# Routed expert blocks: weights copied by DMA, odd chunks' high parts cast on ScalarE, 71 blocks

## What was changed

The copies of the weights of a block's expert (`w1s`, `w2s`) move from ACT to DMAs that SP issues, from SBUF to SBUF. The biases of the up product travel with `w1s`; the bias of the down product is read in place. For odd chunks the cast to the high part is made by ACT behind its Gelu, and DVE keeps the subtraction; for even chunks DVE still makes both. SP's order of loads is new. The number of blocks goes from 72 to 71, the most that the padded lists can need.

```diff
-BLOCKS = 2 * TOKENS // BLOCK + E1
+BLOCKS = (2 * TOKENS + E1 * (BLOCK - 1)) // BLOCK
...
-        WB = take(E1, 4, FK * D, dt=F32R)
+        ROWW = EW + FK
+        WB = take(E1, 2 * ROWW, dt=F32R)
...
+                sp.dma_start(WB[:, :, EW:EW + FK].bitcast(F32),
+                             ffn1[:, (E1 + 1) * EW:FFN1_COLS].rearrange("p (a b) -> p a b", b=FK + 1)[:, 0:E1, 0:FK])\
+                    .then_inc(s_bias, 16)
...
-        w1s = [take(2, FK * D, dt=F32R) for _ in range(2)]
-        w2s = [take(2, FK * D, dt=F32R) for _ in range(2)]
-        b1s = [take(FK) for _ in range(2)]
-        b2s = [take(1) for _ in range(2)]
+        w1s = [take(1, ROWW, dt=F32R) for _ in range(2)]
+        w2s = [take(1, EW, dt=F32R) for _ in range(2)]
+        b1s = [w[:, 0, EW:ROWW].bitcast(F32) for w in w1s]
...
@@ SP
-                with sp.Fori(0, BLOCKS // 2) as q:
-                    load(q, 0)
-                    load(q, 1)
+                def load_w1(q, v):
+                    n, u = q * 2 + v, v % 2
+                    last = q * (2 * FK) + ((v - 2) * FK + FK - 1)
+                    e = expert_of(n)
+                    sp.wait_ge(up_done.sem, up_done.done(last))
+                    sp.wait_ge(gelu_ready.sem, gelu_ready.done(last))
+                    sp.dma_start(w1s[u].bitcast(F32), WB[:, bass.ds(e, 1), 0:ROWW].bitcast(F32)).then_inc(w1_loaded[u], 16)
+
+                def load_w2(q, v):
+                    n, u = q * 2 + v, v % 2
+                    e = expert_of(n)
+                    sp.wait_ge(down_done.sem, down_done.done(q * (2 * FK) + ((v - 2) * FK + FK - 1)))
+                    sp.dma_start(w2s[u].bitcast(F32), WB[:, bass.ds(e, 1), ROWW:ROWW + EW].bitcast(F32))\
+                        .then_inc(w2_loaded[u], 16)
+
+                load_rows(0, 0)
+                load_w1(0, 0)
+                load_rows(0, 1)
+                load_w2(0, 0)
+                load_w1(0, 1)
+                load_rows(0, 2)
+                with sp.Fori(0, (BLOCKS - 3) // 2) as q:
+                    for u in range(2):
+                        load_w2(q, u + 1)
+                        load_w1(q, u + 2)
+                        load_rows(q, u + 3)
...
@@ ACT
-                def take_w1(q, u):
...
-                def take_w2(q, v):
...
                     nc.scalar.activation(gf[k % 2], psU[k][:, :], ACT.Gelu, bias=b1s[u][:, k:k + 1])\
                         .then_inc(gelu_ready.sem, 1)
+                    if k % 2:
+                        act.wait_ge(gelu_ready.sem, gelu_ready.done(m))
+                        act.wait_ge(down_done.sem, down_done.done(m - FK))
+                        nc.scalar.copy(gs[k][0], gf[k % 2]).then_inc(ghigh_act.sem, 1)
...
-                    nc.scalar.activation(yT[u], psO[u][:, :], ACT.Identity, bias=b2s[u]).then_inc(y_ready.sem, 1)
+                    nc.scalar.activation(yT[u], psO[u][:, :], ACT.Identity, bias=biases[:, bass.ds(e, 1), FK])\
+                        .then_inc(y_ready.sem, 1)
...
@@ DVE
                 def split(q, v, k):
                     m = q * (2 * FK) + (v * FK + k)
-                    dve.wait_ge(gelu_ready.sem, gelu_ready.done(m))
-                    dve.wait_ge(down_done.sem, down_done.done(m - FK))
-                    nc.vector.tensor_copy(gs[k][0], gf[k % 2]).then_inc(ghigh_ready.sem, 1)
-                    dve.wait_ge(ghigh_ready.sem, ghigh_ready.done(m))
+                    half = q * FK + (v * (FK // 2) + k // 2)
+                    if k % 2 == 0:
+                        dve.wait_ge(gelu_ready.sem, gelu_ready.done(m))
+                        dve.wait_ge(down_done.sem, down_done.done(m - FK))
+                        nc.vector.tensor_copy(gs[k][0], gf[k % 2]).then_inc(ghigh_dve.sem, 1)
+                        dve.wait_ge(ghigh_dve.sem, ghigh_dve.done(half))
+                    else:
+                        dve.wait_ge(ghigh_act.sem, ghigh_act.done(half))
                     nc.vector.tensor_tensor(gs[k][1], gf[k % 2], gs[k][0].bitcast(F32), ALU.subtract)\
                         .then_inc(split_ready.sem, 1)
```

More of the change, by code:

```diff
@@ L1631, in parts @@
             def parts(e):
-                w = WB[:, e] if e < E1 else WS
-                return w.rearrange("p (l h) c -> p l h c", h=2)
+                if e == E1:
+                    return WS.rearrange("p (l h) c -> p l h c", h=2)
+                return WB[:, e, :].rearrange("p (l c) -> p l c", l=2)[:, :, 0:EW].rearrange("p l (h c) -> p l h c", h=2)
             @block.sync
@@ L1642, in _ @@
                     sp.dma_start(raw[:, e % 2, :], ffn1[:, e * EW:(e + 1) * EW]).then_inc(s_raw[e % 2], 16)
-                sp.wait_ge(s_bias, 16)
+                sp.wait_ge(s_bias, 32)
             @block.vector
@@ L2021, in over_blocks @@
                 body(it + 1, 0)
-            for n in range(BLOCKS - 3, BLOCKS):
+            for n in range(1 + 2 * ((BLOCKS - 4) // 2), BLOCKS):
                 body(n // 2, n % 2, at=n)
@@ L2036, in build @@
             low_ready = steps("b_low_ready", 2)
-            w1_ready = steps("b_w1_ready", 2)
-            w2_ready = steps("b_w2_ready", 2)
+            w1_loaded = [sem(f"b_w1_loaded{u}") for u in range(2)]
+            w2_loaded = [sem(f"b_w2_loaded{u}") for u in range(2)]
+            ghigh_dve = steps("b_ghigh_dve", FK)
+            ghigh_act = steps("b_ghigh_act", FK)
             up_done = steps("b_up_done", 2 * FK)
             gelu_ready = steps("b_gelu_ready", 2 * FK)
-            ghigh_ready = steps("b_ghigh_ready", 2 * FK)
             split_ready = steps("b_split_ready", 2 * FK)
@@ L2055, in _, with expert_of, load_rows @@
             def _(sp):
-                def load(q, u, d=0):
-                    n = q * 2 + u + d
+                def expert_of(n):
+                    return nc.sync.value_load(owner[0:1, bass.ds(n, 1)], min_val=0, max_val=E1 - 1)
+                def load_rows(q, v):
+                    n, u = q * 2 + v, v % 2
                     sp.wait_ge(t_done.sem, t_done.done(n - 2))
@@ L2061, in load @@
                         .then_inc(loaded[u], 16)
-                with sp.Fori(0, BLOCKS // 2) as q:
-                    load(q, 0)
-                    load(q, 1)
+                def load_w1(q, v):
[6 more added lines that the diff above has]
+                def load_w2(q, v):
+                    n, u = q * 2 + v, v % 2
+                    e = expert_of(n)
[8 more added lines that the diff above has]
+                load_rows(0, 2)
+                assert (BLOCKS - 3) % 2 == 0
+                with sp.Fori(0, (BLOCKS - 3) // 2) as q:
[3 more added lines that the diff above has]
+                        load_rows(q, u + 3)
+                load_w2(0, BLOCKS - 2)
+                load_w1(0, BLOCKS - 1)
+                load_w2(0, BLOCKS - 1)
             @block.gpsimd
@@ L2111, in up @@
                         pe.wait_ge(low_ready.sem, low_ready.done(q * 2 + v))
-                        pe.wait_ge(w1_ready.sem, w1_ready.done(q * 2 + v))
+                        pe.wait_ge(w1_loaded[u], q * 16 + (v // 2 * 16 + 16))
                     pe.wait_ge(gelu_ready.sem, gelu_ready.done(m - FK))
-                    product(psU[k][:, :], w1s[u][:, 0, chunk(k)], w1s[u][:, 1, chunk(k)], xT[u][0], xT[u][1], True, True)\
+                    product(psU[k][:, :], w1s[u][:, 0, chunk(k)], w1s[u][:, 0, chunk(FK + k)], xT[u][0], xT[u][1], True, True)\
                         .then_inc(up_done.sem, 1)
@@ L2120, in down @@
                     if k == 0:
-                        pe.wait_ge(w2_ready.sem, w2_ready.done(n))
+                        pe.wait_ge(w2_loaded[u], q * 16 + 16)
                         pe.wait_ge(y_ready.sem, y_ready.done(n - 2))
                     pe.wait_ge(split_ready.sem, split_ready.done(m))
-                    product(psO[u][:, :], w2s[u][:, 0, chunk(k)], w2s[u][:, 1, chunk(k)], gs[k][0], gs[k][1],
+                    product(psO[u][:, :], w2s[u][:, 0, chunk(k)], w2s[u][:, 0, chunk(FK + k)], gs[k][0], gs[k][1],
                             k == 0, k == FK - 1).then_inc(down_done.sem, 1)
@@ L2155, in _ @@
             def _(act):
-                for s in (high_ready, w1_ready, w2_ready, gelu_ready, y_ready):
+                for s in (high_ready, gelu_ready, ghigh_act, y_ready):
                     s.open(act)
@@ L2189, in gelu @@
                     if k == 0:
-                        act.wait_ge(w1_ready.sem, w1_ready.done(q * 2 + v))
+                        act.wait_ge(w1_loaded[u], q * 16 + (v // 2 * 16 + 16))
                     act.wait_ge(up_done.sem, up_done.done(m))
@@ L2198, in output @@
                     n = q * 2 + v
-                    act.wait_ge(w2_ready.sem, w2_ready.done(n))
+                    e = expert_of(n)
                     act.wait_ge(down_done.sem, down_done.done(q * (2 * FK) + (v * FK + FK - 1)))
                     act.wait_ge(yt_done.sem, yt_done.done(n - 2))
-                    nc.scalar.activation(yT[u], psO[u][:, :], ACT.Identity, bias=b2s[u]).then_inc(y_ready.sem, 1)
```

(11 more changed lines are left out.)

## The computation

```python
def _L1_ffn_ref(x, Wr, W1s, b1s, W2s, b2s, W1p, b1p, W2p, b2p):
    B, S, D, F, E, K = (8, 1024, 128, 512, 8, 2)
    gelu = lambda t: jax.nn.gelu(t, approximate=False)
    shared = gelu(x @ W1s + b1s) @ W2s + b2s
    rw = jax.nn.softmax(x @ Wr, axis=-1)
    topw, topi = jax.lax.top_k(rw, K)
    topw = topw / jnp.sum(topw, axis=-1, keepdims=True)
    mask = jnp.sum(jax.nn.one_hot(topi, E, dtype=topw.dtype) * topw[..., None], axis=-2)
    h = gelu(jnp.einsum('bsd,edf->bsef', x, W1p) + b1p)
    priv = jnp.einsum('bsef,efd->bsed', h, W2p) + b2p
    routed = jnp.einsum('bsed,bse->bsd', priv, mask)
    return shared + routed
...
    x = x + _L1_ffn_ref(_layernorm(x, axis=-1), ...)
    return x
```

## Baseline

| What | Value |
|---|---|
| measured time, median of 3 runs | 2774.22 us (2773.47 to 2779.99) |
| the profiled execution's own time | 2773.19 us |
| span of the profile | 2771.3 us |
| mean granted TensorE clock | 0.914 of full speed |
| busy share of the span | PE 83%, DVE 76%, ACT 62%, POOL 32% |
| Gelu of the routed blocks (L2193) | 288 instructions, first at 2204.8 us, last at 2679.5 us |

### Profiler output for the unedited kernel

How to read it: one execution, slowest core, us unless ns; L and a number is a source line. 1 busy time by engine, 2 the same in 40 slices (tenths; PEclk the granted TensorE clock), 3 DMA queues, 4 the chain that set the end, 5 groups by cost and what they waited for, 6 DMA issues and landing times. The chain is left out here.

```text
span 2771.3 us, 49358 instructions
## 1 busy us (share of the span) xinstructions
PE 2302.1 (83%) x11756; PEld 1840.5 (66%) x11756; DVE 2116.0 (76%) x4626; ACT 1713.6 (62%) x2956; POOL 897.8 (32%) x792
## 2 busy tenths in 40 slices
PE   3997987799999898789898985727777799999970
PEld 3995964577777697567887763315556577777750
DVE  7666965577777787877787889666666699999968
ACT  1552333688888645877787873413333488888865
POOL 0000000577777400000000003127777456666650
PEclk9997998899999999999999995858788899999985
DMA  3000000344434392000000001001111122222229
GB/s 141 0 0 1 0 19 0 94 114 113 113 113 112 101 224 67 0 0 0 0 0 1 0 1 55 14 15 52 50 52 51 47 76 82 78 83 78 79 63 364
DMA packets 135028, 169.93 MB, mean 61 GB/s; under 512 B 15872, under 2 KB 90624, under 8 KB 133696
## 3 DMA queue, kind: packets, MB, share of 16 engines
q1 hardware_dynamic: 112960, 124.73, 16.2%
q0 software_dynamic: 17408, 36.21, 3.9%
q10 hardware_dynamic: 4608, 8.39, 0.8%
HBM read 104.84 MB, written 64.42 MB: 61 GB/s over the span
## 5 line engine op out<-in xcount | busy, mean ns | idle before, releaser
L253 PE MATMUL bank<-t 128*128 128x512 f32 (+1 forms) x2232 | 911.9, 409 | 95.9 <-DVE t L1502 69.7
L255 PE MATMUL bank<-t 128*128 128x512 f32 (+1 forms) x2232 | 869.0, 389 | 0.0
L254 PE MATMUL bank<-t 128*128 128x512 f32 (+1 forms) x2232 | 868.9, 389 | 0.0
L253 PEld LDWEIGHTS bank<-t 128*128 128x128 f32 x2232 | 432.9, 194 | 238.8 <-issue 92.0
L255 PEld LDWEIGHTS bank<-t 128*128 128x128 f32 x2232 | 431.0, 193 | 85.2
L254 PEld LDWEIGHTS bank<-t 128*128 128x128 f32 x2232 | 433.6, 194 | 65.9
L2073 POOL DMA_INDIRECT outs_scratch<-t x288 | 293.1, 1018 | 214.8 <-DMA outs_scratch<-t 109.7
L1469 ACT ACTIVATE t<-bank,t 128x512 f32<-128x512 f32 (+1 forms) x504 | 295.1, 640 | 89.7 <-PE bank L255 67.2
L1838 POOL DMA_INDIRECT rows_scratch<-t x256 | 258.4, 1009 | 190.3 <-DVE t L1875 108.6
L1137 POOL TENSOR_TENSOR t<-t 128x512 fp32r<-128x512 f32 x192 | 260.9, 1365 | 132.7 <-ACT t L1091 132.7
L1670 POOL CAST t<-t 128x1024 fp32r<-128x1024 f32 x9 | 9.4, 1041 | 761.1 <-DMA t<-ffn_dram 760.8
(11 more groups left out here) (253 smaller groups left out, 3946.6 us busy)
## 6 DMA issues: line engine op xcount, KB each, us to landing
t<-mask_scratch SPq DMA_DIRECT2D x192, 256.0 KB, 3.3
rows_scratch<-fill SPq DMA_DIRECT2D x72, 264.0 KB, 5.5
t<-rows_scratch SPq DMA_DIRECT2D x72, 264.0 KB, 2.9
t<-outs_scratch SPq DMA_DIRECT2D x32, 512.0 KB, 10.6
X<-xT_dram SPq DMA_DIRECT2D x8, 1024.0 KB, 14.1
out_dram<-X ACTq DMA_DIRECT2D x32, 256.0 KB, 8.1
t<-ffn_dram SPq DMA_DIRECT2D x9, 512.0 KB, 3.5
outs_scratch<-t POOLq DMA_INDIRECT x288, 2.2
```

The costliest lines, as they stand in the source:

```text
L253: nc.tensor.matmul(dst, w_low, x_high, start=start, stop=False)
L254: nc.tensor.matmul(dst, w_high, x_low, start=False, stop=False)
L255: return nc.tensor.matmul(dst, w_high, x_high, start=False, stop=stop)
```

## Timing with the edit

Run time went up by 0.71%.

The changed kernel takes 2793.19 us (median of 6 runs, 2790.76 to 2807.35), against 2774.62 us before (6 runs, 2773.47 to 2779.99). The ratio is 1.0071, with a 95% interval of 1.0049 to 1.0093: slower by 0.7%, where 2755 us had been forecast.

The account below looks back on a forecast made before the run. The prediction took VectorE to pace the routed stage before and TensorE to limit it after; 17 us from TensorE's gaps plus 6.6 us for one block less, minus 4 us of costs, gave about 20 us: 2755 us, range 2747 to 2767 us.

Parts of the forecast that it names:

- stay off the path: Routed stage: two 512 KB DMAs a block replace ScalarE's weight copies, land in about 3.5 us, with roughly 6.5 us until needed.
- the longer hand-over from ScalarE to VectorE: Routed stage: gaps left by longer hand-overs from ScalarE to VectorE were forecast to cost some 3 us in all.
- VectorE sets the pace: Routed stage before the change: VectorE, almost without waits, sets the block period of about 6.65 us.
- TensorE's one pause a block: Before a weight load at 2407.42, right after VectorE's subtraction ends at 2407.40: TensorE lags about 0.24 us once a block.
- up to 0.24 us: Routed stage: once TensorE is the limit, each block gives back at most this, at most 17 us over 71 blocks.
- TensorE's own work: Routed stage: without its gap TensorE's block takes about 6.4 us, so TensorE becomes the limit after the change.
- The block less: Routed stage: running one block fewer was forecast to save another 6.6 us.
- The 1 us for a later start: Start of the routed stage: a cost of 1 us because the first weights now come by DMA.
- The sum of 20 us: Whole kernel: forecast gain of about 20 us, from 17 + 6.6 - 4.
- The other side: Routed stage: copies land late behind row loads and scatters, TensorE waits 0.4 us a block, 28 us in all, 2779 us.

## Looking back

### Why the prediction was wrong

**The main cause.** The prediction said that two DMAs of 512 KB a block replace ScalarE's weight copies and stay off the path, since each lands in 3.5 us and has 6.5 us, "though the row loads and scatters share their engines". The first half is right: they land in 3.2 and 3.4 us, and TensorE's long waits are for something else. The second half is where it failed. The copies raise the traffic of the routed stage from 80 to 225 GB/s, and the landing of a block's fourth scatter goes from 2.24 to 3.04 us. GpSimd waits for that landing in every block before it frees the buffer of row ids; VectorE, in order, waits for GpSimd (49 us of 350, where it was nothing), so it frees the buffer of the rows late; the row load, 2.9 us, is issued late; and TensorE, which had rows about 1 us ahead, starts each transpose 0.12 us after they land. Blocks come every 7.06 us and not 6.66. With the copies cut to 64 of some 1024 values per partition (the products then use mostly the first two blocks' weights) and everything else of the change in place, the kernel took 2756.3 us, 37 us less than the changed kernel's 2793.2 us. With whole copies and GpSimd's wait moved behind the next scatter it took 2769.2 us, 24 us less, at the same slow landing; with small copies that move gave nothing (2756.6 us). So with casts on ScalarE the copies' bytes cost 37 us, and 24 us of that go through GpSimd's wait.

A hint stood in the trace before the change. There the third scatter of a block starts 0.1 us after the row load of 264 KB is issued, and landed 2.9 us after its start, where the second and the fourth took 2.2 us (means over 53 blocks). So another transfer beside a scatter may delay its landing, though the fourth, 1.4 us behind the load's issue, was not delayed and no run tries this alone. The wait for the landing was in the code, with time to spare.

The Trainium skill, on the page "Perfetto Trace Analysis", section "DMA Instruction — SWDGE (GPSIMD)", says that the profiled interval of such a scatter ends when its descriptors are made, not when data has moved. The trace agrees: the instruction takes 0.96 us, and the landing is over 2.24 us after its start. The prediction asked when its own copies land and never when the scatters do.

The Trainium skill, "DMA: Bandwidth & Descriptors", section "Queues, rings and completion order", says that each DMA engine takes turns between the queues that have work, a packet at a time. That would let 4 KB rows of the copies hold up a scatter; the trace shows the delay, and no run here shows the turns, so how the bytes delay a landing stays open.

**The casts on ScalarE.** The prediction allowed 3 us for the longer hand-over from ScalarE to VectorE. With all casts back on VectorE the kernel took 2775.4 us in place of 2793.2, and with the wait moved as well 2754.1 in place of 2769.2. So under whole copies the casts cost 18 and 15 us. Under small copies the kernel with casts on ScalarE ran at 2756.3 us, 2 us above the best kernel with the casts on VectorE, and no such cost is left. A reading that fits, in ScalarE's timeline of the changed kernel (L2210 is the Gelu, L2223 the output of the block before):

```profile
2408.18 0.69 ACT L2210 ACTIVATE t<-bank,t 128x512 f32<-128x512 f32 x1 [0.79 <-PE bank L255]
2408.97 0.62 ACT L2215 CAST t<-t 128x512 fp32r<-128x512 f32 x1
2410.03 0.69 ACT L2223 ACTIVATE t<-bank,t 128x512 f32<-128x512 f32 x1 [0.45 <-issue]
2410.62 1.40 ACT L2210 ACTIVATE t<-bank,t 128x512 f32<-128x512 f32 x2
```

ScalarE, in order, now puts a cast of 0.62 us beside the output (0.69 us), which stood there before too, ahead of the Gelu that VectorE needs before it frees the buffer of the rows. That eats the time by which the rows were early. With whole copies, the wait moved and the casts on ScalarE, TensorE stood before the transposes in 22 of 52 blocks, 0.23 us a block on average, which is nearly the whole distance between the periods of 6.73 and 6.49 us; with the casts on VectorE it stood in none. With small copies the rows were no earlier, under 0.2 us in 47 of 53 blocks, but TensorE hardly waited. That the order on ScalarE is what does it was argued from the timeline and not tried alone.

**What paced the kernel before.** The prediction said that VectorE sets the pace, and that TensorE's one pause a block ends with VectorE's subtraction (at 2407.40, weight load at 2407.42). VectorE was nearly full, but that was not what TensorE waited for. The product that starts there, with its weight load at 2407.42, is the up product of a block's first chunk, which needs the weights copied by ScalarE and does not read that subtraction. The copy in the kernel before:

```profile
2406.30 1.05 ACT L2169 CAST t<-t 128x1024 fp32r x1
```

It ends at 2407.35, and the weight load starts at 2407.42. Two ends 0.05 us apart were candidates, and the wrong one was taken. The trace tells them apart: in all 53 blocks of the window the weight load starts 0.07 us after the end of ScalarE's copy, while its distance from the end of the subtraction varies from 0.05 us after it to 0.07 us before it. A run bears it out: with whole copies by DMA, GpSimd's wait moved and every cast on VectorE, which was busy 330.94 of 350 us as before (330.50), blocks came every 6.49 us instead of 6.66. The kernel before had no time to gain from that wait. So the gain of the change, where it can be had, is from taking the copies off ScalarE, and the move of the casts adds nothing.

**The sizes.** The prediction gave each block up to 0.24 us and TensorE's own work 6.4 us. Measured are 6.49 to 6.51 us when nothing else holds it, a gain of 0.15 to 0.17 us, 11 to 12 us in 71 blocks in place of 17. The block less was put at 6.6 us; alone it took the kernel to 2765.7 us, 9.6 us below the kernel before by the medians, with an interval of 4 to 13 us that holds the 6.6. The 1 us for a later start does not show: the first scatter began at 2222.3 us before and at 2222.2 us after. The sum of 20 us came out only where the delayed landing was taken away: 2754.1 us with the wait moved and the casts on VectorE, 2756.3 us with small copies. Its terms were off in both directions, so that this agreement is in part luck.

**The other side, as the prediction named it**, was a TensorE that waits 0.4 us a block because the copies land late, 2779 us. The carrier was wrong: it was the scatters' landing and then the rows, not the copies. So was the size, though 0.4 us looks alike: the prediction added it to a block of about 6.4 us, while the measured 0.40 us stands above the 6.66 us of the kernel before. Beside the 6.49 us that a block takes when nothing holds it, the loss is 0.57 us a block, and the time came out 14 us higher than 2779.

### What to carry to other kernels

Before moving work to the DMA engines, list every other transfer whose landing some engine waits for, and how much slack each wait has; price the new traffic by what it does to those landings and not by its own deadline alone. A wait for a landing that frees a buffer may be able to stand one instruction later: here that was worth 24 us of 2793 and cost nothing where it gave nothing. Where several double-buffered loops run within a few tenths of a microsecond of each other, relieving one engine shows nothing until the next loop has slack, so an engine that is busy 94% of a window is a suspect and not a verdict; look for the semaphore that TensorE really waits for.

### What the runs showed of the hardware

The fourth scatter of a block, 128 rows of 512 bytes from SBUF to DRAM, landed 2.24 us after its start with 80 GB/s of traffic in all (DMA engines 0.29 busy), and after 3.04 us with 225 GB/s (0.65 busy). With small copies, at 91 GB/s, it took 2.46 us; what makes those 0.2 us stays open. The row load of 264 KB kept its time, 2.90 and 2.88 us; in the stretch shown it was issued (2414.27) when the copies issued at 2408.07 and 2409.61 had had 6.2 and 4.7 us, and they land in 3.2 and 3.4 us. The scatter behind GpSimd's wait also took longer as an instruction, 1.44 us after the change and 1.20 us before, where the others took 0.96 to 0.97 before and 0.96 to 1.08 after; what lengthens it stays open.
